# First x rows loaded at the end of the preceding block, edge weights moved into the blocks' heads, order tables laid anew

## The edit

1. A new class `Ahead` loads the first four (ahead of level 2: two) dense tiles of a block at the end of the block before it, ahead of that block's barrier. The block's own first loads are dropped, and `turn_x` of the first round waits on the new semaphores.
2. The block of edge weights ahead of level 0 becomes a prologue of level 0's block on DVE and ACT, and the block of light weights ahead of level 5 one of level 5's block.
3. In the first block, the clearing of `carry_in` on POOL moves behind the other fills, and the waits for the fills are for fewer of them.
4. `FOLLOW`, `BESIDE_PLANS` of all five levels and `UPDATE_PLANS` of levels 0, 1, 3, 4 and 5 get new due times. The steps stay the same; their order on each engine moves.

```diff
-FOLLOW = {0: (848, 342, 80, 346, 87), 1: (1099, 497, 124, 500, 126), 3: (790, 341, 83, 359, 84),
-          4: (695, 434, 133, 585, 105), 5: (828, 418, 172, 640, 437)}
+FOLLOW = {0: (864, 342, 88, 352, 86), 1: (651, 511, 132, 523, 138), 3: (710, 329, 107, 397, 89),
+          4: (368, 444, 200, 501, 227), 5: (676, 577, 308, 1615, 658)}
 BESIDE_PLANS = {
...
-    5: "carry1 1345 carry2 1385 carry3 1391 carry4 1445 carry5 1368 gask 266 weigh 295 gsum 399 gcopy 464 "
-       "ends 536 turn_x 71 copy_x 134 centre1 85 square1 167 sum1 170 root1 190 norm1 194 turn1 221 "
...
+    5: "carry1 1316 carry2 1301 carry3 1341 carry4 1430 carry5 1462 gask 285 weigh 295 gsum 399 gcopy 464 "
+       "ends 529 turn_x 71 copy_x 140 centre1 85 square1 169 sum1 169 root1 192 norm1 194 turn1 221 "
...
 UPDATE_PLANS = {
-    0: "turn_r 0 gather 50 centre1 208 square1 285 sum1 338 root1 428 norm1 479 turn1 544 exp1 557 "
-       "affine1 618 fold1 702 elu1 758 turn_y 909 rows_y 960",
...
+    0: "turn_r 23 gather 20 centre1 226 square1 272 sum1 300 root1 430 norm1 497 turn1 686 exp1 560 "
+       "affine1 615 fold1 725 elu1 829 turn_y 955 rows_y 1015",
...
@@ Chain.pe
         if stage == "turn_x":
-            pe.wait_ge(self.arrived[j], 16 * it + 16)
+            if not self.ahead:
+                pe.wait_ge(self.arrived[j], 16 * it + 16)
+            elif first(it):
+                pe.wait_ge(self.ahead.rows_ahead[j], self.ahead_count[j])
+            else:
+                pe.wait_ge(self.arrived[j], 16 * it)
...
+class Ahead:
+    def __init__(self, env, alloc):
+        self.env, self.loaded = env, [0] * US
+        self.rows_ahead = [alloc(f"rows_ahead{j}") for j in range(US)]
...
+    def load(self, sp, level, free):
+        for j in range(2 if level == 2 else US):
+            free(j)
+            sp.dma_start(self.env["buf"][j][:, 0, :], self.env["node_rows"](self.env["x"], self.base(level) + j)
+                         ).then_inc(self.rows_ahead[j], 16)
+            self.loaded[j] += 16
...
@@ first block
-                sp.wait_ge(filled, 5 + US)
+                sp.wait_ge(filled, 2)
...
-                for j in range(US):
-                    pool.memset(carry_in[j][:, :, :], 0.0).then_inc(filled, 1)
...
                 pool.memset(eps_t[:, 1:2], EPS * EPS).then_inc(pool_done, 1)
+                for j in range(US):
+                    pool.memset(carry_in[j][:, :, :], 0.0).then_inc(filled, 1)
...
@@ second block, end of SyncE
                 dense_then_source(sp, dense, source, rolled=False)
+                ahead.load(sp, 0, lambda j: sp.wait_ge(c.pe_s[j], c.PE.at(SRC_IT - 1, "turn_x")))
...
@@ the levels
+        prologues = {0: edge_weights, 5: light_weights}
         for level in range(6):
             if level in BESIDE:
-                gather_then_update(nc, locals(), level, weights[level], tables[level], dst_tables)
+                gather_then_update(nc, locals(), level, weights[level], tables[level], dst_tables, prologues.get(level))
             else:
                 relational_beside_dense(nc, locals(), level, tables[level], dst_tables[level])
                 update_rows(nc, locals(), level, dst_tables)
-            if level == 4:
-                light_weights(nc, locals())
...
@@ gather_then_update
             load, store = node_traffic(sp, chain, env["x"], env["out"], node_rows, N_IT, US, base)
-            for j in range(US):
-                load(0, j)
...
         @block.vector
         def _(dve):
+            if weigh_first:
+                weigh_first[0](dve)
...
         @block.scalar
         def _(act):
+            if weigh_first:
+                weigh_first[1](act)
...
@@ update_programs
         def end(sp):
+            def free(j):
+                if level == 4:
+                    sp.wait_ge(dve_s[j], (IT - 1) * DVE_.n + 2)
+                else:
+                    sp.wait_ge(pe_s[j], (IT - 1) * PE_.n + (1 if joined else 2))
+
+            if level < 5:
+                env["ahead"].load(sp, level + 1, free)
```

More of the change, by code:

```diff
@@ L272, with __init__ @@
 class Chain:
-    def __init__(self, env, sem, tag, plan, n, source=False, dve_joins=False, slots=US, after=None, places=None, others=None):
+    def __init__(self, env, sem, tag, plan, n, source=False, dve_joins=False, slots=US, after=None, places=None, others=None, ahead=None):
         self.after = after
-        self.places, self.others = places, others
+        self.places, self.others, self.ahead = places, others, ahead
+        self.ahead_count = list(ahead.loaded) if ahead else None
         self.plan, self.n = plan, n
@@ L537, in pool, with base @@
             pool.tensor_tensor(self.B(j, 4), self.B(j, 4), self.B(j, 1), ALU.add).then_inc(self.pool_s[j], 1)
+class Ahead:
+    def __init__(self, env, alloc):
+        self.env, self.loaded = env, [0] * US
+        self.rows_ahead = [alloc(f"rows_ahead{j}") for j in range(US)]
+    def base(self, level):
+        return ((self.env["DENSE_IT"] + sum(n for l, (n, _) in BESIDE.items() if l < level)) * US
+                + (RELATIONAL_DENSE if level > 2 else 0))
+    def load(self, sp, level, free):
[4 more added lines that the diff above has]
+            self.loaded[j] += 16
 def node_traffic(sp, chain, x, out, node_rows, iterations, slots, base):
@@ L711, in _ @@
                 sp.wait_ge(split_out, 16)
+                sp.wait_ge(filled, 5)
                 sp.dma_start(bias3[0:3].rearrange("k b d -> k (b d)"), bias_dram).then_inc(split_in, 16)
@@ L786, in _ @@
                             ins.then_inc(dve_done, 1)
-                dve.wait_ge(filled, 5 + US)
+                dve.wait_ge(filled, 3)
                 dve.tensor_tensor(same[:, :, 1:P], ids_f[:, 1, :, 1:P], ids_f[:, 1, :, 0:P - 1], ALU.is_equal
@@ L854, in node_rows @@
             return ap[bass.ds(lo, GW), :].rearrange("(p k) d -> p (k d)", p=P)
+        ahead = Ahead(locals(), phase_semaphores(nc, root, ""))
         with ExitStack() as ctx:
@@ L1165, in gnn_kernel @@
         first_part.close()
[L1166 to L1195, removed]
-                dve.wait_ge(v, 11)
-                dve.scalar_tensor_tensor(out=first_src, in0=at_f[:, 0, :], scalar=float(G), in1=at_f[:, 1, :],
-                                         op0=ALU.mult, op1=ALU.add).then_inc(v, 1)
-                dve.tensor_scalar(at_f[:, 1, :], at_f[:, 1, :], float(SEVENTH), None, ALU.mult).then_inc(v, 1)
-                dve.wait_ge(v, 13)
-                dve.tensor_copy(at_i[:, 0, :], at_f[:, 1, :]).then_inc(v, 1)
-                dve.wait_ge(v, 14)
-                dve.tensor_scalar(at_i[:, 0, :], at_i[:, 0, :], 16, None, ALU.logical_shift_right).then_inc(v, 1)
-                dve.wait_ge(v, 15)
-                dve.tensor_copy(at_f[:, 0, :], at_i[:, 0, :]).then_inc(v, 1)
-                dve.wait_ge(v, 16)
-                dve.scalar_tensor_tensor(out=first_src, in0=at_f[:, 0, :], scalar=float(GW - G), in1=first_src,
-                                         op0=ALU.mult, op1=ALU.add).then_inc(v, 1)
-                dve.wait_ge(v, 17)
-                dve.tensor_tensor(first_src, first_src, edge_no[:, :], ALU.subtract).then_inc(v, 1)
-                dve.wait_ge(v, 18)
-                dve.tensor_tensor(first_src, first_src, tmp[:, 2, :], ALU.mult).then_inc(v, 1)
-                dve.wait_ge(v, 19)
-                dve.tensor_tensor(first_src, first_src, edge_no[:, :], ALU.add).then_inc(v, 1)
-                dve.wait_ge(v, 20)
-                dve.tensor_copy(idx_lvl[:, :], first_src).then_inc(v, 1)
-                dve.wait_ge(a, 2)
-                dve.tensor_tensor(w_gcn[:, :], tmp[:, 0, :], wP[:, :], ALU.mult).then_inc(v, 1)
-            @block.scalar
-            def _(act):
-                act.wait_ge(v, 1)
-                act.activation(tmp[:, 0, :], tmp[:, 0, :], ACT.Ln).then_inc(a, 1)
-                act.wait_ge(a, 1)
-                act.activation(tmp[:, 0, :], tmp[:, 0, :], ACT.Exp, scale=-0.5).then_inc(a, 1)
@@ L1236, in gnn_kernel, with edge_weights, vector, scalar @@
                 update_rows(nc, locals(), level, dst_tables)
-            if level == 4:
-                light_weights(nc, locals())
-def light_weights(nc, env):
-    info, tmp, w_light = env["info"], env["tmp"], env["w_light"]
-    with ExitStack() as ctx:
-        sem = phase_semaphores(nc, ctx, "_light")
-        v, a = sem("light_dve"), sem("light_act")
-        block = ctx.enter_context(nc.Block())
-        @block.vector
-        def _(dve):
-            dve.tensor_scalar(w_light[:, :], info[:, 1, :, 2], 1.0, None, ALU.max).then_inc(v, 1)
-            dve.wait_ge(v, 1)
-            dve.tensor_tensor(tmp[:, 1, :], info[:, 0, :, 2], w_light[:, :], ALU.mult).then_inc(v, 1)
-        @block.scalar
-        def _(act):
-            act.wait_ge(v, 2)
-            act.activation(tmp[:, 1, :], tmp[:, 1, :], ACT.Ln).then_inc(a, 1)
-            act.wait_ge(a, 1)
-            act.activation(w_light[:, :], tmp[:, 1, :], ACT.Exp, scale=-0.5).then_inc(a, 1)
```

(79 more changed lines are left out.)

## What the kernel has to compute

```python
x = _layernorm(x + _L0_gnn_ref(x, edge_index, edge_weight, ln_gamma, ln_beta))   # two layers: norm * x[row],
                                                                                # segment_sum, layernorm, elu
x = _layernorm(x + _L1_gnn_ref(x, edge_attr_128, edge_index_t, W_obj, b_obj, W_rel, b_rel))
x = _layernorm(x + _L2_gnn_ref(x, edge_index, W1_self, W1_neigh, b1, W2_self, W2_neigh, b2))   # two layers
x = _layernorm(x + _L3_gnn_ref(x, edge_index))       # norm = deg**-0.5[row] * deg**-0.5[col]
```

## Where the time went without the edit

| what | value |
|---|---|
| time, median of 3 runs | 4001.34 us (3997.2 to 4002.31) |
| the profiled execution's own time | 3987.92 us |
| its span | 3986.0 us, 67720 instructions |
| PE matmul busy | 3217.3 us (81%) |
| DVE busy | 2817.5 us (71%) |
| ACT busy | 2415.5 us (61%) |
| POOL busy | 2343.2 us (59%) |
| granted TensorE clock, mean | 0.934 of full speed |
| DMA | 196 GB/s, HBM read 467.64 MB, written 312.10 MB |

### One profiled run, no edit

The page is one execution under the profiler, slowest core; times in us unless marked ns, Lnnn a source line. Parts: engine busy times, 40 slices in busy tenths (PEclk is TensorE's granted clock), DMA queues, the critical chain, the costliest instruction groups (busy, mean ns, idle before and its releaser), DMA issues. The chain is left out here.

```text
span 3986.0 us, 67720 instructions
## 1 busy us (share of the span) xinstructions
PE 3217.3 (81%) x24692; PEld 2863.7 (72%) x24692; DVE 2817.5 (71%) x3601; ACT 2415.5 (61%) x3788; POOL 2343.2 (59%) x2097
## 2 busy tenths in 40 slices
PE   5968899958878699788699668998889987899652
PEld 5956777747768588677699657886578877788552
DVE  6967788848877588778355678883288876888531
ACT  0037799937757588677366238884488843788210
POOL 5774678737743577122666437773177731774476
PEclk9978999979999899999899889999899998999875
DMA  2343577647767455375688675647656496564541
GB/s 71 100 141 111 195 252 246 220 172 262 269 244 271 151 186 190 134 262 204 195 255 250 207 274 173 199 139 247 217 180 199 134 337 252 172 196 139 191 148 52
DMA packets 310954, 780.75 MB, mean 196 GB/s; under 512 B 73823, under 2 KB 102705, under 8 KB 310712
## 3 DMA queue, kind: packets, MB, share of 16 engines
q1 hardware_dynamic: 245112, 667.11, 47.5%
q0 software_dynamic: 62720, 101.20, 10.7%
q10 hardware_dynamic: 2880, 9.18, 0.6%
HBM read 467.64 MB, written 312.10 MB: 196 GB/s over the span
## 5 line engine op out<-in xcount | busy, mean ns | idle before, releaser
L1414 POOL DMA_INDIRECT ring<-level,idx_lvl x784 | 866.0, 1105 | 563.8 <-POOLq L266 326.1
L494 DVE TENSOR_REDUCE small<-buf 128x7 f32<-128x896 f32 x560 | 602.7, 1083 | 362.8 <-ACT buf L427 326.7
L360 PEld LDWEIGHTS psum<-center,buf 128*128 128x128 f32 x5880 | 707.0, 197 | 151.0 <-issue 82.2
L360 PE MATMUL psum<-center,buf 128*128 128x128 f32 x5880 | 743.9, 283 | 88.5 <-ACT buf L422 72.3
L351 PE MATMUL psum<-ident,buf 128*128 128x128 f32 x4312 | 583.5, 283 | 252.0 <-DMA buf<-in_x_dram 92.8
L351 PEld LDWEIGHTS psum<-ident,buf 128*128 128x128 f32 x4312 | 494.9, 145 | 307.2 <-DVE buf L488 100.6
L455 ACT ACTIVATE buf<-psum,cols 128x896 f32<-128x896 f32 x560 | 595.9, 1098 | 90.6 <-PE psum L351 89.5
L427 ACT ACTIVATE buf<-psum 128x896 f32<-128x896 f32 x420 | 383.5, 916 | 249.6 <-PE psum L360 248.1
L488 DVE TENSOR_TENSOR buf<-psum,small 128x896 f32<-128x896 f32 x448 | 479.8, 1082 | 35.4 <-ACT small L447 34.1
L515 DVE SCALAR_TENSOR_TENSOR buf<-buf 128x896 f32<-128x896 f32 x252 | 270.7, 1087 | 86.3 <-ACT buf L455 85.2
L2032 DVE TENSOR_TENSOR buf<-psum,extra 128x896 f32<-128x896 f32 x168 | 182.5, 1086 | 192.0 <-PE psum L1901 117.0
(11 more groups left out here) (207 smaller groups left out, 6083.9 us busy)
## 6 DMA issues: line engine op xcount, KB each, us to landing
level<-buf SPq DMA_DIRECT2D x280, 448.0 KB, 3.2
extra<-sums SPq DMA_DIRECT2D x168, 448.0 KB, 4.8
buf<-level SPq DMA_DIRECT2D x168, 448.0 KB, 5.5
sums<-extra SPq DMA_DIRECT2D x140, 448.0 KB, 6.1
buf<-in_x_dram SPq DMA_DIRECT2D x112, 448.0 KB, 5.3
out_dram<-buf SPq DMA_DIRECT2D x112, 448.0 KB, 2.9
extra<-match SPq DMA_DIRECT2D x105, 448.0 KB, 5.5
ring<-match SPq DMA_DIRECT2D x35, 448.0 KB
```

What stands on the lines that cost most here:

```text
L360: mm = pe.matmul(ps(j)[:, at], B(j, k)[:, at], m, start=not bias, stop=not bias or last_of_bank(t))
L494: step(dve.tensor_reduce(small[:, j, 4 if last else 0, :], wide(B(j, 5 if last and not source else 2)), AX_X, ALU.add))
L1414: pool.indirect_dma_start(out=rows[n % IN][:, k * P:(k + 1) * P], out_offset=None, in_=table, in_offset=bass.IndirectOffsetOnAxis(ap=idx_l ...
```

## On the chip

New time over old: 0.9843, so faster.

The changed kernel took 3936.32 us (median of 4, 3935.36 to 3938.47) against 3999.46 us before (4 runs): ratio 0.9843, 95% interval 0.9825 to 0.9860, 63 us less. The forecast was 3946 us, between 3900 and 3985.

What follows compares the result with a forecast made beforehand. One chain at the blocks' heads was taken to bound the kernel: barrier, first x tile's load, transposes. Savings of 37.5 us there and a guessed 18 us from orders, together about 55, took 4001.3 to 3946 us, range 3900 to 3985.

Steps and rivals of the forecast that it cites:

- The heads' 37.5 us: At the blocks' starts: tiles loaded ahead, weights beside the first transposes and clearing beside the first load save 37.5 us.
- The term that was a guess: the orders: Across the levels' rounds: the new order of nearly every step gains 18 us, half a per cent.
- The rival, stalls from moved steps: In dense rounds and updates: in-order engines meet moved steps too early, losing about 105 us, about 4069 us; slower, 0.06.

## Looking back

### Why the prediction was right, and where its sizes were off

The main cause of the 63 us, in two parts that were timed apart: loading the first tiles ahead of the barriers and moving weights and clearing beside other work, with the old orders, took 34.4 us off (3994.89 to 3960.48 us), and the new orders alone 27.1 us (3994.89 to 3967.82 us). Within the orders the largest share is level 0's, 21.1 of the 22.7 us by the traces' spans. More than half of that is the order of SyncE's transfers: with one due time moved, that of the edge tiles' loads, level 0 was 13.0 us shorter and the kernel 10.3 us faster. The direction and the first part were reasoned; that the total came within 10 us of the forecast is in part luck, as the second part was a guess.

- **The heads' 37.5 us came out near in sum.** A head is the time from a block's barrier until its engines work. The forecast took 11.7 us for level 0, 5.6 for level 5, 3.5 for each of four other heads, and 6.2 for the clearing in the first block. From the barrier to DVE's first reduction in level 0 it was 20.3 us before and 8.7 after, 11.6 less. From the barrier to PE's start it was 6.0 and 1.4 us in level 5 (4.6 less, 1.0 below the forecast), and 4.7, 3.4, 3.7 and 3.2 us less in levels 1, 2, 3 and 4, 14.9 together. The first block is 6.1 us shorter. That makes 37.2 us. The kernel with the heads alone measured 34.4 us, and its interval (ratio 0.9891 to 0.9947) holds 21 to 44. In level 0 the two parts overlap: the heads alone made it 12.2 us shorter, but on top of the new orders only 5.6 (464.5 to 458.9 us).
- **Gains at a barrier did reach the end, by the medians.** Block by block the trace of the kernel with the heads alone seemed to say otherwise: levels 3 and 4 took 496.3 and 497.3 us against 495.3 and 497.1, though PE began 3.5 us earlier. In the profiled execution of the old kernel TensorE had the full clock after the first 20 us of levels 1, 3 and 4; in that of the kernel with the heads alone it fell back to half in all three (0.90 on average from 20 to 55 us). The same code of level 4 took 497.1 and 504.6 us in two executions, at a granted clock of 1.00 and 0.87 in the 35 us from 20 us on. By this, the gain was masked and not lost. That is argued from traces and not shown by a run that sets the clock: a kernel with transposes added to keep PE busy over the barriers took 3960.85 us, no less than without them. The Trainium skill, TensorE: Matmul & The Clock Gate, "What's actually happening", calls the clock's ramp run-variable; the pair of executions of level 4 agrees, with 0.56 and 0.50 in the first 20 us.
- **The term that was a guess: the orders.** They were put at 18 us, with "local moves of due times suggest a small effect of either sign". By the median they were worth 27.1 us; the interval, 14 to 35 us, holds the 18 too. What the guess lacked could have been read before: in two dense rounds of level 0, 137.6 us, DVE waited 8.7 us for loads of edge tiles, and SyncE's queue stood 80.5 us for dense tiles to store, with such loads behind the store. With one edge tile's loads in each round put ahead of a store, and another's ahead of a dense tile's load, the rounds went from 68.8 to 65.3 us, DVE's waits to 0.5 us. The Trainium skill, DMA: Bandwidth & Descriptors, "Anatomy of one DMA — SWDGE (gpsimd) path", says that a wait on a semaphore happens on the sequencer that issues and not in the DMA engines; the trace agrees: SyncE issued nothing between 1012.0 and 1021.7 us while GpSimd issued seven gathers, and SyncE's loads left in the 5.1 us after it.
- **The rest of the orders.** With that one number level 0's last dense round took 55.3 us, with all new orders 47.5, of which the update behind it gave back 1.9; which of the other due times did this wasn't tried apart. In level 1 it is the table of the joins, `FOLLOW`: the last dense round and the update behind it took 270.3 us with its old values and 261.2 with the new ones, the step orders being new in both.
- **The rival, stalls from moved steps,** did not come in the change as made: the feared loss was 2.2 us in each dense round, and in levels 1, 3, 4 and 5 the second to fourth round took 62.9 us before and 62.8 to 63.1 after. It is real all the same: with only the table of the joins put back to its old values, the kernel took 3984.02 us (ratio to before 0.9977, against 0.9843 of the whole change), and level 3 took 510.2 us in place of 490.7. Orders of steps and joins are laid for each other; a local move isn't a small one by nature.

The time came out 9.7 us below the forecast. By the medians that is 9.1 us that the orders gave beyond their 18, less 3.1 of the heads, 1.6 that the whole change gave beyond its two halves, 1.9 by which the kernel before itself was measured lower the second time (3999.46 against 4001.34 us), and 0.2 of rounding. The whole gain, 56 to 70 us by its interval, lies just above the 55 of the forecast, but none of these terms alone is larger than the measurements can blur: the intervals of the two halves reach some 10 us to either side.

### What to carry to other kernels

Where one in-order queue both stores results and loads the next inputs, look at what each store waits for: a load that stands behind a store leaves late by what is left of the store's wait. Moving such loads forward is cheap to try; here one number of a table gave 10.3 us. Loads for the next block can leave before the barrier, and weights can run beside the first transposes; here the sum read from the timeline, 37.5 us, came to 37.2 us at the heads and to 34.4 us (21 to 44) in the kernel's time. Before a difference of a few microseconds in one block is explained, compare the granted clock of the same stretch and a block that the change doesn't touch.

### What the runs showed of the hardware

Nearly the same code of a block took 802 to 814 us (the second block, in eight kernels), and the same code 497.1 and 504.6 us (level 4, in two). For level 4 the difference goes with the granted clock: 1.00 against 0.87 in 35 us of the first dense round, with 216 against 187 matmuls done. In the four kernels with the old orders of steps and joins, sixteen starts of levels 1, 3, 4 and 5 can be compared. From PE's start to the eighth stored dense tile it was 179.2 to 180.1 us in the five where the granted clock was 1.00 from 20 to 55 us, and 181.9 to 187.8 in the eleven where it was 0.85 to 0.90. In the first 20 us behind the barriers ahead of levels 0, 1, 3, 4 and 5, the granted clock was 0.50 to 0.77 of full speed in all eight traces, a mix of 1.2 and 2.4 GHz or 1.2 GHz throughout, whether PE began at once or 4 us later.
